# float32 transposes and divided LayerNorm work in the last stage of a Trainium2 kernel, with half of the PSUM copies on VectorE

**Profile.** One profiled execution on the slowest core, in us unless ns is written; L12 is line 12 of the kernel. 1 busy time (PEld: TensorE's weight loads), 2 busy tenths in 40 slices (PEclk: granted clock), 3 DMA queues, 4 the chain that ended last, 5 costly groups with the idle time before them and its releaser, 6 DMA issues. The chain is left out here.

```text
span 1880.2 us, 25810 instructions
## 1 busy us (share of the span) xinstructions
PE 1496.7 (80%) x9612; PEld 884.6 (47%) x9612; DVE 988.2 (53%) x1610; ACT 779.6 (41%) x996; POOL 374.6 (20%) x312
## 2 busy tenths in 40 slices
PE   3589888886729999994899999999999973656444
PEld 2445454442728888882444453544535431222222
DVE  2455566551353354332645645556454526888873
ACT  1144444454213334331243444435334334677673
POOL 0000002000033223101221111211111012554642
PEclk8799999999559999997899999999999986778777
DMA  6233323331325445514110100101000040000000
GB/s 191 72 72 75 77 67 69 66 59 45 139 92 180 167 141 192 185 40 160 35 36 1 36 14 24 36 1 36 13 24 2 2 152 11 12 11 11 22 12 23
DMA packets 43672, 122.29 MB, mean 65 GB/s; under 512 B 6848, under 2 KB 11712, under 8 KB 39616
## 3 DMA queue, kind: packets, MB, share of 16 engines
q1 hardware_dynamic: 36240, 101.67, 18.1%
q0 software_dynamic: 5760, 18.88, 3.3%
q10 hardware_dynamic: 1584, 0.46, 0.1%
HBM read 81.28 MB, written 23.07 MB: 55 GB/s over the span
## 5 line engine op out<-in xcount | busy, mean ns | idle before, releaser
L507 DVE TENSOR_REDUCE w_neg_max<-ps 128x2 f32<-128x512 f32 x256 | 173.6, 689 | 116.6 <-PE ps L699 114.7
L607 ACT ACTIVATE w_probs<-ps 128x512 f32<-128x512 f32 (+1 forms) x256 | 131.8, 543 | 149.4 <-PE ps L719 149.4
L987 DVE TENSOR_REDUCE c_neg_max<-ps 128x4 f32<-128x1024 f32 x128 | 155.4, 1223 | 48.1 <-PE ps L1121 47.5
L1059 ACT ACTIVATE c_probs<-ps 128x1024 f32<-128x1024 f32 x128 | 124.5, 1037 | 36.6 <-PE ps L1139 36.5
L2064 PE MATMUL ps<-f_w,f_xqT 128*128 128x512 bf16 x256 | 89.4, 527 | 29.6 <-DVE f_h L1939 20.6
L695 PE MATMUL ps<-w_kT,w_qT 99*64 99x256 bf16 x1024 | 106.2, 288 | 5.5 <-DVE w_neg_max L507 4.2
L1121 PE MATMUL ps<-c_kT,c_qT 48*128 48x256 f32 x512 | 63.4, 337 | 53.5 <-DVE c_neg_max L987 38.1
L699 PE MATMUL ps<-w_mask_q,identb 128*128 128x512 bf16 x256 | 101.4, 396 | 0.0
L716 PE MATMUL ps<-w_qT,w_kT 102*128 102x512 bf16 (+1 forms) x256 | 90.7, 357 | 9.1 <-DVE w_neg_max L507 5.0
L1121 PEld LDWEIGHTS ps<-c_kT,c_qT 48*128 48x128 f32 x512 | 41.4, 200 | 103.5 <-DVE c_neg_max L987 51.5
L719 PE MATMUL ps<-w_mask_k,identb 128*128 128x512 bf16 (+1 forms) x256 | 89.9, 354 | 0.0
(11 more groups left out here) (286 smaller groups left out, 3296.4 us busy)
## 6 DMA issues: line engine op xcount, KB each, us to landing
m_wgu<-in_m_wgu SPq DMA_DIRECT2D x8, 1408.0 KB, 6.1
y_d<-m_y SPq DMA_DIRECT2D x8, 1280.0 KB, 6.3
c_qT<-c_q_hi SPq DMA_DIRECT2D x64, 128.0 KB, 4.4
c_w_raw<-in_f_w SPq DMA_DIRECT2D x8, 1024.0 KB, 6.8
m_w_raw<-in_f_w SPq DMA_DIRECT2D x8, 1024.0 KB, 7.3
m_wd<-in_m_wd SPq DMA_DIRECT2D x8, 768.0 KB, 6.8
c_ctxT<-in_ctxT SPq DMA_DIRECT2D x8, 512.0 KB, 3.7
c_qT<-c_q_lo SPq DMA_DIRECT2D x32, 128.0 KB, 4.8
```

The source lines that it names most:

```text
L507: nc.vector.tensor_reduce(neg_max[:, t, h:h + 2], bank(*j).rearrange("p (h k) -> p h k", h=2), AX.X, ALU.max, negate=True).then_inc(done[j ...
L607: nc.scalar.activation(weights(n), src, ACT.Exp).then_inc(done[jobs.slot(j)], 1)
L987: nc.vector.tensor_reduce(neg_max[:, t, :, 2 * ip:2 * ip + 2, gi], banks(*j).rearrange("p r (i k) -> p r i k", i=2), AX.X, ALU.max, negate ...
L1059: nc.scalar.activation(probs[:, n % RING, :, :], banks(*j), ACT.Exp).then_inc(done[jobs.slot(j)], 1)
```

**Old kernel.**

| what | before |
|---|---|
| median of 3 runs | 1885.54 us |
| the profiled execution, its own time | 1882.01 us |
| its span in the profile | 1880.2 us |
| TensorE busy in the span | 1496.7 us (80%) |
| VectorE busy | 988.2 us (53%) |
| ScalarE busy | 779.6 us (41%) |
| GpSimd busy | 374.6 us (20%) |
| mean granted TensorE clock | 0.899 |

**Computes.**

```python
def rms_norm(x):
    return x * jax.lax.rsqrt(jnp.mean(x * x, axis=-1, keepdims=True) + EPS)

def act_quant(x):
    scale = 127.0 / jnp.clip(jnp.max(jnp.abs(x), axis=-1, keepdims=True), 1e-05)
    q = jnp.clip(jnp.round(x * scale), -128.0, 127.0) / scale
    return x + jax.lax.stop_gradient(q - x)

def bitlinear158(x, w, b):
    xq = act_quant(rms_norm(x))
    wq = weight_quant(w)
    return jnp.einsum('bsd,od->bso', xq, wq) + b

h = jax.nn.silu(bitlinear158(x, w1, b1))          # 512 -> 2048
h = jax.nn.gelu(h, approximate=False)
h = layer_norm(h, ln_g, ln_b)                     # over 2048
return bitlinear158(h, w2, b2)                    # 2048 -> 512
# and outside: x = x + tanh(g_ffn[1]) * (this, of layernorm(x))
```

**Modification.** For each pair: (1) TensorE transposes the float32 values that still hold MAGIC, for the input in two parts of one bank, for the second product in chunks of four 128x128 blocks that alternate between two banks; the copy out of PSUM takes MAGIC away and writes bfloat16. GpSimd's two subtractions are gone. (2) The copies for tile 0 are made by ScalarE and those for tile 1 by VectorE, which does them after its step `h` of tile 1 and before its step `shift`. (3) Tile 0 of LayerNorm: ScalarE normalizes with scale and bias, GpSimd multiplies with ln_g and then adds ln_b; VectorE makes no pass over it. Tile 1 keeps its two VectorE passes, the second now in `shift`. (4) The maximum and the squares go tile by tile, tile 1 first.

```diff
@@ gpsimd
                 if what == "xq":
-                    for i in range(2):
-                        pool.wait_ge(s["rounded1"], b * 2 + i + 1)
-                        nc.gpsimd.tensor_tensor(xq[:, i, :], xc[:, i, :], magic[:, :].to_broadcast([P, DM]),
-                                                ALU.subtract).then_inc(s["xq_done"], 1)
...
                 if what == "stats":
                     pool.wait_ge(s["ve2_done"], b + 1)
                     power(rstd2, ve2).then_inc(s["rstd2_done"], 1)
+                    pool.wait_ge(s["rstd2_done"], b * 2 + 1)
+                    nc.gpsimd.tensor_tensor(shift0[:, :], shift0[:, :], rstd2[:, 0:1], ALU.mult).then_inc(s["rstd2_done"], 1)
                 if what == "affine0":
-                    pool.wait_ge(s["affine0"], b * 2 + 1)
...
+                    pool.wait_ge(s["normed"], b + 1)
+                    nc.gpsimd.tensor_tensor(y[:, 0, :], y[:, 0, :], ln_g[:, :], ALU.mult).then_inc(s["scaled"], 1)
+                    pool.wait_ge(s["scaled"], b + 1)
                     nc.gpsimd.tensor_tensor(y[:, 0, :], y[:, 0, :], ln_b[:, :], ALU.add).then_inc(s["affine0"], 1)
                 if what == "quantize":
                     pool.wait_ge(s["ve3_done"], b + 1)
                     power(rms2, ve3).then_inc(s["rms2_done"], 1)
-                    for i in range(2):
-
-                        pool.wait_ge(s["q2T_full"], b * 2)
-                        pool.wait_ge(s["rounded2"], b * 2 + i + 1)
-                        nc.gpsimd.tensor_tensor(q2[:, i, :], y[:, i, :], magic[:, :].to_broadcast([P, INNER]),
-                                                ALU.subtract).then_inc(s["q2_done"], 1)
@@ vector
+                if what == "q2_transpose" and t == 1:
+
+                    dve.wait_ge(s["mm2_full"], b * 2)
+                    for c in range(IBANKS):
+                        dve.wait_ge(s["q2T_full"], b * 8 + 4 + c + 1)
+                        nc.vector.tensor_scalar(q2T[:, t, c * 4:c * 4 + 4, :], q2T_psum(c), MAGIC, None, ALU.subtract
+                                                ).then_inc(s["q2T_done1"], 1)
...
                 if what == "shift":
...
-                    dve.wait_ge(s["q2_done"], b * 2)
-                    for i in range(2):
-                        nc.vector.scalar_tensor_tensor(out=y[:, i, :], in0=z[:, i, :], scalar=mv2[:, i, 0:1], in1=ln_g[:, :],
-                                                       op0=ALU.subtract, op1=ALU.mult).then_inc(s["shifted"], 1)
-                if what == "affine":
-
-                    dve.wait_ge(s["rstd2_done"], b + 1)
-                    dve.wait_ge(s["shifted"], b * 2 + 2)
+                    dve.wait_ge(s["q2T_full"], b * 8)
+                    nc.vector.scalar_tensor_tensor(out=y[:, 1, :], in0=z[:, 1, :], scalar=mv2[:, 1, 0:1], in1=ln_g[:, :],
+                                                   op0=ALU.subtract, op1=ALU.mult).then_inc(s["shifted"], 1)
+                    dve.wait_ge(s["rstd2_done"], b * 2 + 1)
+                    dve.wait_ge(s["shifted"], b + 1)
                     nc.vector.scalar_tensor_tensor(out=y[:, 1, :], in0=y[:, 1, :], scalar=rstd2[:, 1:2], in1=ln_b[:, :],
                                                    op0=ALU.mult, op1=ALU.add).then_inc(s["affine1"], 1)
@@ scalar
                 if what == "x_transpose":
-                    act.wait_ge(s["xT_full"], b + 1)
-                    nc.scalar.activation(xqT[:, :, :, :], xT_psum, ACT.Copy).then_inc(s["xT_done"], 1)
+                    for i in range(2):
+                        act.wait_ge(s["xT_full"], b * 2 + i + 1)
+                        nc.scalar.activation(xqT[:, i, :, :], xT_psum, ACT.Identity, bias=unmagic[:, :]).then_inc(s["xT_done"], 1)
...
                 if what == "shift":
-                    act.wait_ge(s["rstd2_done"], b + 1)
-                    act.wait_ge(s["shifted"], b * 2 + 1)
-                    nc.scalar.activation(y[:, 0, :], y[:, 0, :], ACT.Copy, scale=rstd2[:, 0:1]).then_inc(s["affine0"], 1)
+                    act.wait_ge(s["rstd2_done"], b * 2 + 2)
+                    act.wait_ge(s["q2T_full"], b * 8)
+                    nc.scalar.activation(y[:, 0, :], z[:, 0, :], ACT.Identity, bias=shift0[:, :], scale=rstd2[:, 0:1]
+                                         ).then_inc(s["normed"], 1)
...
-                if what == "q2_transpose":
+                if what == "q2_transpose" and t == 0:
 
                     act.wait_ge(s["mm2_full"], b * 2)
-                    act.wait_ge(s["q2T_full"], n + 1)
-                    nc.scalar.activation(q2T[:, t, :, :], q2T_psum, ACT.Copy).then_inc(s["q2T_done"], 1)
+                    for c in range(IBANKS):
+                        act.wait_ge(s["q2T_full"], n * 4 + c + 1)
+                        nc.scalar.activation(q2T[:, t, c * 4:c * 4 + 4, :], q2T_psum(c), ACT.Identity, bias=unmagic[:, :]
+                                             ).then_inc(s["q2T_done0"], 1)
@@ tensor
                 if what == "q2_transpose":
-                    pe.wait_ge(s["q2_done"], n + 1)
-                    pe.wait_ge(s["q2T_done"], n)
-                    for k in range(IT):
-                        op = nc.tensor.transpose(q2T_psum[:, k, :], q2[:, t, k * P:k * P + P], identb[:, :])
-                    op.then_inc(s["q2T_full"], 1)
+                    pe.wait_ge(s["rounded2"], n + 1)
+                    for c in range(IBANKS):
+
+                        if c > 1:
+                            pe.wait_ge(s[f"q2T_done{t}"], b * 4 + c - 1)
+                        elif t:
+                            pe.wait_ge(s["q2T_done0"], b * 4 + 3 + c)
+                        else:
+                            pe.wait_ge(s["q2T_done1"], b * 4)
+                        for k in range(4):
+                            at = (c * 4 + k) * P
+                            op = nc.tensor.transpose(q2T_psum(c)[:, k, :], y[:, t, at:at + P], ident[:, :])
+                        op.then_inc(s["q2T_full"], 1)
```

More of the change, by code:

```diff
@@ L1755, in ffn @@
     magic = sb("f_magic", [P, 1])
+    unmagic = sb("f_unmagic", [P, 1])
     w_deq = sb("f_w_deq", [P, 2])
@@ L1768, in ffn @@
     xc = sb("f_xc", [P, 2, DM])
-    xq = sb("f_xq", [P, 2, DM], BF16)
     xqT = sb("f_xqT", [P, 2, KT, P], BF16)
@@ L1779, in ffn @@
     rstd2 = sb("f_rstd2", [P, 2])
+    shift0 = sb("f_shift0", [P, 1])
     sum_sq = sb("f_sum_sq", [P, 2])
@@ L1787, in ffn, with q2T_psum @@
     deq2 = sb("f_deq2", [P, 2])
-    q2 = sb("f_q2", [P, 2, INNER], BF16)
     q2T = sb("f_q2T", [P, 2, IT, P], BF16)
     names = ("w1_loaded", "w2_loaded", "b1_loaded", "ln_loaded", "b2_loaded", "made", "b2_gated",
-             "stats1_done", "factor1", "centred", "small1", "q_scale1_done", "rounded1", "xq_done", "x_biased",
+             "stats1_done", "factor1", "centred", "small1", "q_scale1_done", "rounded1", "x_biased",
              "xT_full", "xT_done", "mm1_full", "deq1_done", "h_done", "silu_done", "gelu_done",
-             "stats2_done", "ve2_done", "rstd2_done", "shifted", "affine0", "affine1", "squared", "ve3_done", "rms2_done", "small2",
-             "q_scale2_done", "rounded2", "q2_done", "q2T_full", "q2T_done", "mm2_full", "added", "stored")
+             "stats2_done", "ve2_done", "rstd2_done", "shifted", "normed", "scaled", "affine0", "affine1", "squared", "ve3_done", "rms2_done", "small2",
+             "q_scale2_done", "rounded2", "q2T_full", "q2T_done0", "q2T_done1", "mm2_full", "added", "stored")
     s = {n: sem("f_" + n) for n in names}
     H_BANK, QT_BANK, Y_BANK, XT_BANK = 0, IBANKS, IBANKS + 2, IBANKS + 3
-    xT_psum = ps[:, XT_BANK, :].bitcast(BF16).rearrange("p (t k n) -> p t k n", t=2, k=KT)
-    q2T_psum = ps[:, QT_BANK:QT_BANK + 2, :].rearrange("p a n -> p (a n)").bitcast(BF16).rearrange("p (k n) -> p k n", k=IT)
+    xT_psum = ps[:, XT_BANK, :].rearrange("p (k n) -> p k n", k=KT)
+    def q2T_psum(c):
+        return ps[:, QT_BANK + c % 2, :].rearrange("p (k n) -> p k n", k=IT // IBANKS)
     def rounds(eng, step):
@@ L1806, in rounds @@
                  ("affine0", 0, 0), ("xq", 2, 0), ("add", -1, 1), ("x_transpose", 2, 0), ("deq1", 2, 0), ("mm1", 2, 0),
-                 ("affine", 0, 0), ("quantize", 0, 0)]
+                 ("square", 0, 0), ("quantize", 0, 0)]
         def full_round(r):
@@ L1845, in _ @@
             nc.gpsimd.memset(magic[:, :], MAGIC).then_inc(s["made"], 1)
-            pool.wait_ge(s["made"], 1)
+            nc.gpsimd.memset(unmagic[:, :], -MAGIC).then_inc(s["made"], 1)
             def power(out, base):
@@ L1869, in step @@
                     power(rstd2, ve2).then_inc(s["rstd2_done"], 1)
+                    pool.wait_ge(s["rstd2_done"], b * 2 + 1)
+                    nc.gpsimd.tensor_tensor(shift0[:, :], shift0[:, :], rstd2[:, 0:1], ALU.mult).then_inc(s["rstd2_done"], 1)
                 if what == "affine0":
-                    pool.wait_ge(s["affine0"], b * 2 + 1)
+                    if isinstance(b, int) and b == 0:
+                        pool.wait_ge(s["ln_loaded"], 32)
```

(56 more changed lines are left out.)

**Estimate beforehand.** VectorE's in-order list, with its waits, was taken to set the middle round. Five rounds cost 20 us, the drain saves 9 and the ramp 3: +8, so 1893 us, range 1870 to 1914.

**Effect.** The kernel now needs 1.8% more time.

The changed kernel takes 1917.66 us (median of 4 runs, 1914.74 to 1920.29) against 1884.18 us for the kernel before, run beside it: a ratio of 1.0175, 95% interval 1.0134 to 1.0216. It is slower by about 33 us, and above the predicted range.

A forecast was written before the change was run, and what follows sets the result against it.

The forecast's parts named there:

- What bounds the middle: Middle of the last stage: VectorE's in-order list, busy 32.3 of 37.3 us with its waits, sets the round.
- The size of a middle round: Five middle rounds: each some 4 us longer, 20 us in all, from later `add`, held small operations and shorter input path.
- the second holding: Middle round: small VectorE operations held to the end of GpSimd's second pass, another 4 us or so before the input's scale.
- the shorter path of the input: Middle round: without GpSimd's f_q and f_xq passes and with float32 transposes, the input's path shortens by some 3 us.
- The 1 us of slack: Middle round: slack of about 1 us, set with the 3 us saving against the two delays of about 4 us.
- The drain: End of the last stage: no input work; two pairs each lose a 3.6 us f_q and some maximum, together about 9 us.
- The ramp: Start of the last stage, ahead of the five full rounds: the change saves 3 us.
- The way to a faster kernel: Middle rounds: VectorE slips small operations between GpSimd's two passes; round about 36.5 us, time about 1870; faster by over 0.5%: 0.25.

**Why the prediction missed.**

The prediction put the changed kernel at 1893 us, 8 us above before, with a range up to 1914; it took 1917.66 us. The main cause of the slowdown is that GpSimd's longer work on tile 0 of LayerNorm (a multiply and an add of 4.5 us each, where there was one) holds up VectorE's operations at two places: ahead of the scale for the next input in the five full rounds in the middle, and at VectorE's second pass over tile 1 in the drain, the rounds at the stage's end. With two waits that only move the start of these GpSimd passes, behind the scale and behind VectorE's passes over tile 1, the kernel took 1881.51 us, 0.9983 of the kernel before (0.9972 to 0.9995); with the first alone 1887.02, with the second alone 1911.25.

- **What bounds the middle: right in the main.** The prediction said that VectorE's in-order list sets the round, and that the small operations behind the first held one would be held to the end of GpSimd's second pass, "another 4 us or so". The operation that makes the scale took 4.13 us where it had taken 0.16. Keeping GpSimd off until the scale is made took the round from 42.2 back to 37.4 us. The last leg of a round, from the scale to the next `h` (VectorE's pass that takes the first product out of PSUM), runs over ScalarE as well: VectorE waits there for ScalarE's squares, 3.11 us before and 1.95 after.
- **The size of a middle round: nearly right.** Forecast was 4 us more in each of five rounds, 20 us; measured 23.8. `add`, which adds the second product to x and stands behind VectorE's wait for the transposes, comes 2.8 us later in a round, not 4 (18.4 us after the round's first pass `h`, where it was 15.6). The scale comes 6.8 us later, so the second holding took 4.0 of these, as forecast. From there the next round starts after 11.0 us instead of 13.2, so the shorter path of the input gave 2.2 us, not 3. The 1 us of slack that was taken off does not show: 2.8 + 4.0 - 2.2 is the whole 4.6 us by which this round grew. That the total came so near is in part luck, as these errors go both ways.
- **The drain: the step that failed.** It was put at 9 us less, "each of its two pairs gets rid of a 3.6 us f_q and of some of the maximum"; it took 8.0 us more, a miss of 17 us. The holding that the prediction worked out for the middle was not looked for there. In the middle GpSimd's multiply stands behind a small step for the next input. In the drain there is no input to quantize, so the multiply starts as soon as ScalarE has normalized tile 0, in the middle of VectorE's two passes over tile 1, whose second one then takes 6.43 us instead of 2.35, with `add` and TensorE's second product behind it. With GpSimd waiting for these passes the drain takes 83.35 us instead of 93.35 in the profiled execution, and the whole kernel 6.4 us less by the medians. The rest of the miss is the saving itself: without the collision the drain is only 2 us shorter than before. GpSimd's new multiply of 4.5 us stands in the chain from the normalization to the maximum, and ScalarE idles 5.62 us there until GpSimd's second pass is done. That it gives back what the missing f_q (GpSimd's subtraction of MAGIC) saved fits this, but part of that idle time comes from the wait itself, and the two were not separated.
- **The ramp (what stands ahead of the five full rounds): put at 3 us less, measured 1.0 more.** The start did get shorter, by 1.8 us up to the first `h` of pair 1 (39.9 us from the stage's first bn_stats instead of 41.7). But the last round of the ramp quantizes an input beside GpSimd's two passes too and grew from 34.5 to 37.2 us: the operation that makes the scale takes 4.13 us there as well. The prediction counted five rounds with the holding, and there are six.
- **The way to a faster kernel that it named** (VectorE slips its small operations in between the two GpSimd passes, 1870 us) did not come about: two of four got through, and the last one was held. With GpSimd kept off until they are done, the round is 37.4 us, not the 36.5 it was priced at, as VectorE then waits 2.41 us for GpSimd's second pass.
- **VectorE taking half of the copies** is not what costs. With all copies back on ScalarE the kernel took 1917.31 us, the same; its middle rounds were 2 us longer and its drain 11 us shorter, as the later copies put GpSimd's start behind that of VectorE's second pass.

That each of the two engines is shut out for a whole instruction is how the Trainium skill describes it too (SBUF — State Buffer, "Who interferes with whom"): a VectorE instruction with two SBUF inputs contends with a GpSimd instruction that reads SBUF, and whoever issues first has the shared port for the whole instruction. The traces agree: 4.13 us for an operation on two elements per partition beside a pass of 4.49, and 0.74 us, not longer, for `add`, with one input in PSUM, beside GpSimd's pass over x.

One thing was removed that nobody meant as protection: before, GpSimd's f_xq passes waited for the rounded input, so no GpSimd pass could start between the first held operation and the scale. With LayerNorm's tile 0 put back as before, but these passes gone, the addition of b2 to x moved into that place and held the scale for 2.27 us; the kernel took 1922.38 us, and 1909.30 once that addition waited for the scale.

What stays open: the wait that keeps GpSimd off until the scale is made gave 30.6 us, but that is not the price of the holding which the change added. It also takes away the 3.37 us for which the kernel before held its first small operation in each round, and what a like wait would gain in the kernel before was not run. And what is left between the kernel with LayerNorm's tile 0 put back and waiting (1909.30 us) and before was not taken apart, beyond the drain collision that its trace still shows (6.48 us for the second pass over tile 1).

**What to carry to other kernels.**

When a pass is moved to GpSimd, look for every VectorE operation with two SBUF inputs, or a plain tensor-scalar from SBUF, that can start beside it, in each phase of the pipeline separately: its cost is not the GpSimd time but what stands behind the VectorE operation that is shut out. A semaphore wait that starts the GpSimd pass after a short critical chain of VectorE can be worth more than the work moved: here one such wait was worth 30.6 us and another 6.4. And when an operation is removed, ask what its waits kept apart.

**What the runs showed of the hardware.**

Which operations are shut out depends on the operation and where its inputs lie, not on its size. Beside GpSimd's pass of 4.49 us a reciprocal of 128x2 with one SBUF input took 0.17 us, and beside one of 4.50 us (in the kernel that waits for VectorE's tile 1) a reduction of 128x2048 took 2.28 us, 2.29 without it, while a scalar_tensor_tensor with two SBUF inputs took 4.13 us and, in the kernel with tile 0 put back, a tensor_scalar with one, beside GpSimd's addition of b2 to x, took 2.27 us, until that addition ended.

In one stretch of the changed kernel TensorE's granted clock rose from its lower to its full level under float32 transposes alone. Stretches view of the changed kernel's drain: 9.18 us of idle, then 32 transposes from 1860.27, then the second product from 1868.03 (length; busy us and instructions of PE, PEld, DVE, ACT, POOL; the clock is the third figure from the end):

```profile
1860.20:1864.00 3.80, 3.14 (x14) 2.74 (x15) 3.38 (x10) 3.17 (x5) 0.26 (x1) 0.50 0.00 0
1864.00:1868.00 4.00, 3.86 (x20) 2.79 (x19) 1.90 (x3) 1.36 (x2) 0.63 (x2) 0.67 0.00 0
1867.00:1868.00 1.00, 0.88 (x8) 0.65 (x7) 1.00 (x2) 0.00 (x0) 0.00 (x0) 1.00 0.00 0
1868.00:1871.70 3.70, 3.65 (x18) 1.49 (x16) 3.51 (x4) 2.10 (x1) 1.23 (x1) 1.00 0.00 0
1878.50:1884.70 6.20, 6.15 (x16) 2.05 (x16) 0.00 (x0) 3.22 (x4) 3.55 (x1) 0.58 0.02 4
```

The clock is 0.50 (1.2 GHz) up to 1864.00, 0.67 in the 4 us behind, of which the last one has 1.00 (2.4 GHz) with transposes alone, and 1.00 from 1868.00 on, where 16 matmuls take 3.62 us; after the 6.84 us that TensorE then waits for the held `add` the same 16 take 6.16 us at 0.58. In the kernel whose GpSimd waits for VectorE's tile 1 the like 32 transposes ran at 0.50 from 1854.50 to 1862.50, and the 16 matmuls behind a wait of 2.57 us took 5.30 us at 0.68. So the clock adds to what the collision in the drain costs, but of the slower product only 0.9 us (6.16 - 5.30) goes with the longer wait. The Trainium skill (TensorE: Matmul & The Clock Gate, "Part 4: PE-mode transpose") says that the full clock does not engage for transposes, as they do not count as busy in the same way. This trace differs: the clock rose with nothing but transposes behind 9.18 us of idle, and the trace decides.
